# A gather woven with an LSTM recurrence: 16 slots in an unbroken walk instead of 15 with a pause, and unused products behind the bare steps

**Profiler page.** One profiled execution on the slowest core, in us unless ns is written; L12 is line 12 of the kernel. 1 busy time (PEld: TensorE's weight loads), 2 busy tenths in 40 slices (PEclk: granted clock), 3 DMA queues, 4 the chain that ended last, 5 costly groups with the idle time before them and its releaser, 6 DMA issues. The chain is left out here.

```text
span 6524.7 us, 124467 instructions
## 1 busy us (share of the span) xinstructions
PE 4741.0 (73%) x43504; PEld 4030.9 (62%) x43515; DVE 3295.2 (51%) x8703; ACT 2860.2 (44%) x6643; POOL 2607.8 (40%) x2967
## 2 busy tenths in 40 slices
PE   4666488999999999999999557773261656860856
PEld 2333288989999999989899553223230656330855
DVE  3445365656666665656566225559943334230212
ACT  2333266666666665666666213332250221240632
POOL 1344376656556565655565000013305234007034
PEclk8555599999999999999999558886685777995978
DMA  1111143323233232323332000000031222031222
GB/s 44 50 56 56 62 146 115 109 92 119 97 104 105 94 110 89 108 90 107 100 115 69 1 1 0 3 2 0 0 103 39 69 68 57 7 87 52 64 58 71
DMA packets 290006, 443.78 MB, mean 68 GB/s; under 512 B 41348, under 2 KB 186886, under 8 KB 281350
## 3 DMA queue, kind: packets, MB, share of 16 engines
q1 hardware_dynamic: 273158, 403.95, 19.4%
q0 software_dynamic: 16384, 33.59, 1.7%
HBM read 340.06 MB, written 97.39 MB: 67 GB/s over the span
## 5 line engine op out<-in xcount | busy, mean ns | idle before, releaser
L893 PE MATMUL bank<-dg_table,dg_one_hot 128*128 128x144 bf16 x27648 | 1912.3, 228 | 23.4 <-DVE dg_products L1092 12.7
L893 PEld LDWEIGHTS bank<-dg_table,dg_one_hot 128*128 128x128 bf16 x27648 | 1839.3, 101 | 41.6 <-DVE dg_products L1092 16.8
L830 POOL TENSOR_TENSOR dg_products<-dg_products 128x576 f32<-128x576 f32 x512 | 720.3, 1407 | 997.9 <-DVE dg_one_hot L1078 996.7
L1092 DVE TENSOR_TENSOR dg_products<-bank,dg_weight 128x432 f32<-128x432 f32 x1536 | 916.3, 600 | 114.8 <-POOL dg_folded L838 87.3
L1062 DVE TENSOR_TENSOR bank<-bank,dg_gate_c 128x8 f32<-128x8 f32 x1024 | 178.3, 174 | 1009.7 <-ACT bank L973 998.4
L1016 ACT ACTIVATE dg_cell_distance<-dg_index,dg_minus_cell 128x1152 bf16<-128x1152 bf16 x512 | 637.9, 1246 | 13.9 <-DMA dg_index<-cell_index 13.9
L1021 ACT ACTIVATE dg_one_hot<-dg_cell_distance 128x1152 bf16<-128x1152 bf16 x512 | 593.4, 1159 | 57.4 <-PE bank L893 50.1
L871 PE MATMUL bank<-dg_hidden,dg_v_w 128*128 128x8 f32 x2048 | 390.8, 263 | 270.3 <-DVE dg_hidden L1070 268.0
L871 PEld LDWEIGHTS bank<-dg_hidden,dg_v_w 128*128 128x128 f32 x2048 | 353.2, 213 | 316.2 <-DVE dg_hidden L1070 309.0
L975 ACT ACTIVATE dg_tanh_cell<-bank 128x8 f32<-128x8 f32 x1024 | 181.3, 177 | 621.2 <-DVE bank L1065 621.2
L832 POOL TENSOR_TENSOR dg_products<-dg_products 128x288 f32<-128x288 f32 x512 | 408.2, 797 | 40.2
(11 more groups left out here) (421 smaller groups left out, 8215.0 us busy)
## 6 DMA issues: line engine op xcount, KB each, us to landing
dg_index<-cell_index SPq DMA_DIRECT2D x512, 288.0 KB, 3.4
dg_table<-window_table SPq DMA_DIRECT2D x64, 1728.0 KB, 8.3
tap_weight<-df_weight SPq DMA_DIRECT2D x16, 1296.0 KB, 4.8
dg_weight<-tap_weight SPq DMA_DIRECT2D x64, 324.0 KB, 8.5
window_table<-df_windows SPq DMA_DIRECT2D x16, 864.0 KB, 3.5
ex_slot_inputs<-ex_slots_in SPq DMA_DIRECT2D x40, 256.0 KB, 3.3
ex_slots_in<-ex_slot_inputs SPq DMA_DIRECT2D x40, 256.0 KB
ex_slot_outputs<-ex_slots_out SPq DMA_DIRECT2D x40, 256.0 KB, 2.3
```

The costliest lines, as they stand in the source:

```text
L830: pool.tensor_tensor(by[:, 0:4, :], by[:, 0:4, :], by[:, 4:8, :], ALU.add).then_inc(s_add, 1)
L893: mm = pe.matmul(bank(tri)[:, at * UNIT:(at + 1) * UNIT], hot[n % HELD][c][:, tap * TILE:(tap + 1) * TILE], table[k][:, c, g, e, :], start ...
L1092: dve.tensor_tensor(prod[n % 2][:, m * PER_BANK:(m + 1) * PER_BANK, :].rearrange("p t (w c) -> p (t w) c", c=GC), bank(TRI * q + tri)[:, 0 ...
```

**Starting point.**

| | us |
|---|---|
| time, median of 3 runs | 6542.77 (6532.22 to 6544.8) |
| the profiled execution's own time | 6526.39 |
| its span in the trace | 6524.7 |
| mean granted clock of PE over the span | 0.816 of 2.4 GHz |
| PE busy | 4741.0 (73%) |
| DVE, ACT, POOL busy | 3295.2, 2860.2, 2607.8 |

**Task.**

```
i, f, o = sigmoid(x_t @ U + h @ V + b)   c~ = tanh(x_t @ U_c + h @ V_c + b_c)
c = f * c + i * c~                        h = o * tanh(c)
```

**Patch.** The walk is rewritten. A tile is cut into 16 slots of exactly 27 products, and the 64 tiles follow one another without a pause: step t stands in slot 16q + s with t = 16q + s - 137 (`LAG` = 8 x 16 + `SHIFT` 9), which leaves nine slots for the last pair's hops. So there are 137 slots of gather alone, 887 woven slots and 137 bare steps. The hops move to slots 1 to 8 of the next tile. Of the chunk-1 one-hots, ACT no longer builds those of groups 2, 3 and 4 on even tiles and of group 2 on odd ones (counted as `divmod(n - 2, 8)` does); DVE builds them with its own comparison. POOL's `fold` waits for a one-hot a second time, behind its first addition. SP's loops are written out. And behind every bare step (`last_step`) PE does `KEEP_BUSY` = 16 bf16 products of 144 columns into a PSUM bank that nobody reads.

```diff
-    SLOTS = 15
-    LEAD = TILE - IMG * SLOTS
+    SLOTS = 16
+    SHIFT = 9
+    LAG = IMG * SLOTS + SHIFT
+    KEEP_BUSY = 16
...
+    def far_by_scalar(n):
+
+        q, i = divmod(n - 2, G)
+        return i not in ((2, 3, 4) if q % 2 == 0 else (2,))
...
+    def walk(slot, hops, step):
+
+        for q in range(S.TILES):
+            for s in range(SLOTS):
+                t = SLOTS * q + s - LAG
+                slot(q, s, t if t >= 0 else None)
+                if q:
+                    hops(q - 1, s)
+        for s in range(SHIFT):
+            step(SLOTS * S.TILES + s - LAG)
+            hops(S.TILES - 1, s)
+        for t in range(SLOTS * S.TILES + SHIFT - LAG, TPI * TILE):
+            step(t)
...
# POOL, fold
-                early = hots_by(q, 2 * g + 1) if g < G - 1 else hots_by(q + 1, 0)
-                paced = (q + 1) % IMG != 0
-                if paced or g < G - 1:
-                    pool.wait_ge(s_hot, START + min(early, RING + GROUPS))
+                pool.wait_ge(s_hot, START + nears_by(q, 2 * g + 1))
                 pool.wait_ge(s_product, START + AHEAD + TRIPLES * (n + 1))
                 pool.tensor_tensor(by[:, 0:4, :], by[:, 0:4, :], by[:, 4:8, :], ALU.add).then_inc(s_add, 1)
+                pool.wait_ge(s_hot, START + nears_by(q + g // (G - 1), (2 * g + 2) % SLOTS))
...
# PE
+            def slot(q, s, t):
+                for u in range(PER_SLOT * s, PER_SLOT * (s + 1)):
+                    gather(q, u)
                 if t is not None:
                     step(t)
+            def hops(q, s):
+                if s == 3:
+                    turn(q)
+                if s == 4:
+                    project(q)
+                if q % 2:
+                    if s == 5:
+                        variance(q // 2)
+                    if s == 7:
+                        gate(q // 2, 0, CG)
+                        gate(q // 2, 1, 0)
+                    if s == 8:
+                        gate(q // 2, 2, 1)
+
+            def last_step(t):
+                if t == SLOTS * S.TILES - LAG:
+                    pe.wait_ge(s_product, START + AHEAD + TRI * S.TILES)
+                step(t)
+                for _ in range(KEEP_BUSY):
+                    pe.matmul(bank(0)[:, 0:UNIT], hot[0][0][:, 0:TILE], table[0][:, 0, 0, 0, :], start=True, stop=True)
...
# ACT
+            def slot(q, s, t):
+                n = G * q + 2 + s // 2
                 if t is not None:
                     step(t)
+                if n < GROUPS and far_by_scalar(n):
+                    if s % 2:
                         one_hot(n)
                     else:
                         distance(n)
...
+            def hops(q, s):
+                if s == 3:
+                    copy_turned(q)
+                if s == 4:
+                    store_x(q)
+                if q % 2:
+                    if s == 5:
+                        inverse_std(q // 2)
+                    if s == 7:
+                        gate_input(q // 2, 0, CG)
+                        gate_input(q // 2, 1, 0)
+                    if s == 8:
+                        gate_input(q // 2, 2, 1)
...
# DVE
                 for tri in others:
                     weigh(q, tri)
-                for n, part in hots_in(q, s):
-                    if part == 0:
-                        one_hot(n)
+                n = G * q + 2 + s // 2
+                if n < GROUPS and (s % 2 == 0 or not far_by_scalar(n)):
+                    one_hot(n, s % 2)
                 if s == 10:
                     sum_window(q, 0)
...
+            def hops(q, s):
                 if s == 1:
                     sum_window(q, 1)
-                if s == 5:
+                if s == 6 and q % 2:
                     normalise(q // 2)
```

More of the change, by code:

```diff
@@ L748, in hidden, with fars, nears, nears_by @@
         return hs[t // TILE % 2][:, t % TILE:t % TILE + 1, :].rearrange("c o w -> c (o w)")
-    def units_by(s):
-        return UNITS * (s + 1) // SLOTS
+    PER_SLOT = UNITS // SLOTS
     def triples_by(s):
[L756 to L778, removed]
+        return PER_SLOT * (s + 1) // PER_TRIPLE
+    def far_by_scalar(n):
+        q, i = divmod(n - 2, G)
+        return i not in ((2, 3, 4) if q % 2 == 0 else (2,))
+    far_count = [0]
+    for n in range(GROUPS):
+        far_count.append(far_count[-1] + far_by_scalar(n))
+    def fars(n):
+        return far_count[n + 1]
+    def nears(n):
+        return 2 * (n + 1) - far_count[n + 1]
+    def nears_by(q, s):
+        n = min(G * q + 2 + s // 2, GROUPS)
+        return nears(n - 1) + (0 if n == GROUPS else 1 + (s % 2 and not far_by_scalar(n)))
+    def walk(slot, hops, step):
[10 more added lines that the diff above has]
+            step(t)
     core.start_counts()
@@ L792, in _ @@
             image_cells = cells.rearrange("(i j) s -> i j s", i=IMG)
[L794 to L811, removed]
+            for q in range(S.TILES):
+                j, b = divmod(q, IMG)
+                k = q % 2
+                sp.wait_ge(s_gathered, START + TRI * (q + 1))
+                sp.dma_start(table[k][:, :, :, :, :].rearrange("p c g e u -> p (c g e u)"), image_windows[b]).then_inc(s_table[k], 16)
+                sp.wait_ge(s_product, START + TRI * (q + 1))
+                sp.dma_start(weight[k][:, :], image_weights[b, j]).then_inc(s_weight[k], 16)
+                for g in range(G):
+                    n = G * q + g
+                    if n >= RING:
+                        sp.wait_ge(s_hot, START + nears(n - RING))
+                        sp.wait_ge(s_hot_far, START + fars(n - RING))
+                    row = image_cells[b, j:j + 1, g * TAPS * TILE:(g + 1) * TAPS * TILE]
+                    sp.dma_start(index[n % RING][:, :], row.broadcast_to([TILE, TAPS * TILE])).then_inc(s_index[n % RING], 16)
         @block.gpsimd
@@ L919, in gate @@
                     pe.wait_ge(s_v, START + pair + 1)
-                if n == 2 and (pair + 1) % NPAIR:
+                if n == 2:
                     pe.wait_ge(s_gx, START + NG * pair + 2)
[L922 to L940, removed]
+                pe.matmul(gate_at(g), wu[:, g, :], v[:, :, :].rearrange("c b t -> c (b t)"), start=True, stop=True).then_inc(s_gmm, 1)
+            def slot(q, s, t):
+                for u in range(PER_SLOT * s, PER_SLOT * (s + 1)):
+                    gather(q, u)
                 if t is not None:
                     step(t)
[L944 to L948, removed]
@@ L963, in _ @@
             pe.wait_ge(s_zero, START + 3)
-            phases(slot, after, rest, step)
+            walk(slot, hops, last_step)
         @block.scalar
@@ L1050, in _ @@
             for n in range(2):
-                distance(n)
-                one_hot(n)
-            phases(slot, after, rest, step)
+                if far_by_scalar(n):
+                    distance(n)
+                    one_hot(n)
+            walk(slot, hops, step)
         @block.vector
@@ L1155, in _ @@
             for n in range(2):
-                one_hot(n)
-            phases(slot, after, rest, lambda t: step(t, lambda: None))
+                one_hot(n, 0)
+                if not far_by_scalar(n):
+                    one_hot(n, 1)
+            walk(slot, hops, lambda t: step(t, lambda: None))
             dve.wait_ge(s_res, START + IMG * TPI)
```

85 lines of the change are left out of this document (17 added, 68 removed).

**Outcome.** New time over old: 0.9655, so faster.

The changed kernel takes 6310.51 us (median of 4 runs, 6307.4 to 6323.38) against 6537.88 for the kernel before (6532.22 to 6544.8): a ratio of 0.9655, 95% interval 0.9638 to 0.9673. That is 227 us less; 6323 was predicted. The profiled execution is the longest of the four (6323.38 us, span 6321.6; mean granted clock 0.845 where the other three have 0.849 to 0.851), and the profiled execution of the kernel before was a short one (6526.39).

A forecast was written before the change was run, and what follows sets the result against it. PE bounds the woven part, the serial chain through PE, ACT and DVE the bare steps. Gather alone 262, woven 2330 and tail 321 sum to 2913 us against 3133.5, 220 less: median 6323, range 6255 to 6475.

The forecast's parts named there:

- The pauses: Between blocks: six of 25.0 us and one of 19.8 go, 169.8 us; their steps and hops return as woven PE time.
- The two tile sizes: Woven part: a tile takes 40.1 us without a pair's hops and 44.0 with them, 42.05 in the mean.
- DVE's extra load: Woven tiles: additional one-hots and `sum_window` in fuller slots make the chain late, net +0.3 us per tile, bounds 0 and 3.0.
- The wait at `inverse_std`: Woven tiles with a pair's hops: PE's wait for the hidden state shrinks from 2.38 us to about 1.2 to 1.4.
- Gather alone: First eight tiles plus nine slots, before steps are woven in: 262 us, bounds 250 and 278.
- The tail's size: 137 bare steps: 117 at 2.07 us, 20 at half clock at 3.37, plus 12: 321 us, bounds 296 and 466.
- The tail's mechanism: Bare steps: clock falls once, at the last pair's `inverse_std`, after about 2.5 us of waiting, and returns after 20 steps.
- Rival 1: Bare steps: the clock does not come back after its fall; tail 466 us instead of 321, total 6468; chance 0.15.
- Rival 2: Bare steps: the clock never falls, 25 us less, 6298; shares the chance 0.62 with the forecast case.
- Rival 3: Woven slots bound by the chain, not PE: 2.45 to 2.5 us instead of 2.32, 133 us more, 6456; chance 0.13.
- Rival 4: Woven part: POOL's later additions stretch the two-slot cycle; loss beyond 0.50 us per group, 6766 at 1 us; chance 0.07.
- Rival 5: The wait of a pause turns up in the woven slots: 170 us back, 6493; chance 0.03.

The follow-up runs named there:

- e6: Changed kernel plus 20 unused products where TensorE waits for `inverse_std` in slot 7 of woven tiles with a pair's hops: 6344.82 us, ratio 0.9679.
- e8: Changed kernel without POOL's second wait for a one-hot, still 16 unused products: 6432.15 us, ratio 0.9845.
- e12: Changed kernel with 22 unused products, woven and tail waits filled, first bare step's DVE wait removed, POOL's second wait only from tile 8: 6250.84 us, ratio 0.957.
- e3: Changed kernel with 12 unused products per bare step instead of 16: 6377.37 us, ratio 0.9767.
- e2: Changed kernel, but ACT builds every chunk-1 one-hot again, as before: 6365.97 us, ratio 0.9743.
- e7: The e6 kernel, also without the first bare step's wait for DVE's last product and with 32 more products covering the last `inverse_std`: 6284.08 us, ratio 0.9621.
- e9: Changed kernel without POOL's second wait for a one-hot and with 22 unused products instead of 16: 6303.06 us, ratio 0.9647.

**Why the prediction was right, point by point.**

The total owes something to luck. The three stages came out at 2928.8 us in the trace, 16 over the 2913 of the sum, and the profiled execution at 6323, 17 over the 6306 forecast for it. But the median of the runs lies 12.9 us under the profiled execution, where I had added 16.4, and these 29 us the other way put it at 6310.5 against 6323.

- **The pauses (170 us gone; the steps and the fourth pair's hops are back in the slots).** Right: woven 2335.6 us against 2330. The two tile sizes were off in opposite ways: 39.5 us without a pair's hops (40.1 predicted) and 45.05 with (44.0).
- **DVE's extra load (0.3 us per tile).** Too high: the plain tile came out at 39.2 + 0.3 with the 0.59 of the added step in it, so the rest came to -0.3. PE idled 39.20 - 38.51 = 0.69 us in the old tile and 39.50 - 39.34 = 0.16 in the new one.
- **The wait at `inverse_std`.** 1.45 us against 1.2 to 1.4, right but for 0.05. The clock behind it was undersized: I had 0.5 us for it; filling the wait (e6), which does not let the step start sooner, gave 33 us in 27 pairs, 1.2 each.
- **Gather alone.** 267.8 against 262. POOL's second wait holds it back by 12 us (255.6 in e8 and 255.4 in e12, which leave it out), a cost I put at nothing; the woven part gets it back, which is luck.
- **The tail's size.** 325 against 321, full clock 2.06 against 2.07, products hidden: right, but of two errors that cancel, one in the cost of a slow step and one in their number. At half clock 3.11 against 3.37: mis-sized, since I added the products to the step's loads as if nothing overlapped.
- **The tail's mechanism.** "I expect one fall", at `inverse_std`, and a return after 20 steps. That fall came, behind a wait of 1.70 us where I expected 2.5, and its 61.3 us at 3.11 are some 20 steps. I had missed the other fall, at the entry, 20.4 us. The reason I gave for the return, that TensorE "would be busy all the time", was wrong: e3 and the 163.5 us of e6 show full busy time at half clock without return. The number of steps is therefore luck of this kernel's timing; the same 16 products gave tails of 325, 381 and 433 us in the changed kernel, e6 and e8. And what I took for granted, that the clock stays once it is back, failed in e2, e6, e7 and e8. Rival 1, given 0.15, is what e8 nearly shows.
- **Rival 2** (the clock never falls in the tail). It held in no kernel with 16 products. The Trainium skill (TensorE: Matmul & The Clock Gate, "Why this matters for your kernels") would have the clock held through waits as short as these, and raised by continuous work. The traces have it falling behind a wait of 1.45 us and, in e6, staying down through 163.5 us of work; the measurement decides.
- **Rival 3** (chain-bound slots) fell: plain slots are 2.32 us. **Rival 4** (POOL past its turning point) fell with e9. **Rival 5** fell with the woven stretch.

**What to carry to other kernels.**

Where unused work is to keep a clock up, a count that only just does makes a stretch's time depend on edits made elsewhere: here 16 unused products gave tails of 325, 329, 381 and 433 us with the same bare steps (e2 has the 329), while 22, still hidden, gave 303, 310 and 315, and 297 with the waits covered. Before an edit is blamed or praised, cut the time into stages and see whether the stage it touches has moved. And a short wait of TensorE can cost nearly as much again by the clock that it loses: 33 us in the woven part here, beside 40.5 us of waits. Hidden filler in the wait gives back the clock, though not the wait.

**What the runs showed of the hardware that was not expected.**

- The records' busy share of TensorE does not tell whether its clock returns: busy 374 of 381.5 us (e3) it read 0.53, busy 269.58 of 269.6 us (end of e8) it never returned, and busy 6.40 of 6.40 us in the kernel before it did. What the chip looks at instead was not measured by itself and stays open.
- The clock fell behind a wait of only 1.45 us, in 20 cases of 27, and in the bare steps of e7 and e8 behind none longer than 0.6 us.
- DVE's one-hots take 519 ns in the median when POOL's last three additions are kept off them and 832 when they aren't (e8), at most 1439. POOL's own largest addition is not lengthened (1406 and 1407 ns in the median). The Trainium skill says this (SBUF — State Buffer, "SBUF: two separate sides"): DVE in some modes and GpSimd take a shared port in turn, each for a whole instruction. These numbers agree as far as they go; that it is a port isn't shown here. The woven slots lost 15 us by it (e8), though DVE was busy 126 us longer there (1697.8 against 1572.1): most of it was time that DVE had to spare.
